# A three-stage decoder kernel: rope work moved to the end of its step in self-attention, and the start of the feed-forward stage moved into the last group of cross-attention

### What is the reference?

```python
x = x + self_attention(layernorm(x))        # 32 heads of 16, 8 key heads, rope, causal, dense with bias
x = x + cross_attention(layernorm(x), ctx)  # 32 heads of 128, 8 key heads, rope, padding mask, Wq Wk Wv Wo
x = x + ffn(layernorm(x))                   # 1792 wide, int4 weights in groups of 128 with scales

def layernorm(x):  return (x - mean(x)) / sqrt(var(x) + 1e-5)
def ffn(x):        return (silu(x @ Wg.T) * (x @ Wu.T)) @ Wd.T      # W = q * scale of its group
def rope(x):       return x * cos + rotate_half(x) * sin
```

### Which lines change?

It has two parts. In the merged stage the high and low halves of the roped queries and keys (`rope_hi`, `rope_lo`) go from the front of a step to behind the evictions, the four masked subtractions of `rope_lo` are cut into two and two over two steps, the output rows of the dense layer go to the front of the evictions and of the products, and most lists of places shift by a step. At the border to the feed-forward stage, a new class `FfnHead` holds its tiles, weights and semaphores, made before cross-attention; the last group of the last key head follows a list of its own, `tail`, in which the root, normalisation, transposition and split of the first twelve tiles and the first four gate and up weight blocks are woven between the transposes, products with the values and output rows that were there. The first transfers of feed-forward weights are issued in that last turn. The feed-forward stage begins with the root of the last four tiles, and the down weights follow each of the two first `h` steps.

```diff
@@ -415,13 +415,13 @@
         UNITS, FIRST = 16, 6
         LN, LN_T = (-10, -10, -9, -8), (-10, -9, -8, -7)
-        PROJ = (-6, -5, -3, 2, 5)
+        PROJ = (-6, -6, -2, 2, 6)
         SPREAD = (-3, -1, 3, 7)
-        V, V_TURN = (-6,), (0,)
-        CT = (0, 1, 3, 5)
-        KEY = (6, 7, 8, 9, 12, 13, 14, 15)
-        VALUE = (5, 6, 7, 8, 11, 12, 14, 15)
-        SPLIT = (1, 2, 3, 4, 5, 6, 7, 8, 9, 9, 10, 10, 11, 12, 13, 14)
+        V, V_TURN = (-5,), (0,)
+        CT = (1, 3, 4, 5)
+        KEY = (7, 8, 9, 10, 12, 13, 14, 15)
+        VALUE = (5, 6, 7, 8, 12, 13, 15, 16)
+        SPLIT = (1, 2, 3, 4, 5, 6, 8, 9, 9, 10, 10, 11, 11, 12, 13, 14)
         CHUNK = [("v", 0, k) for k in range(KT)] + [("k", n) for n in range(4)]
         CHUNK += [("v", 1, k) for k in range(KT)] + [("k", n) for n in range(4, 8)]
         steps = []
...
@@ -444,8 +444,6 @@
             unit("softmax", 0)
             put("ln", LN)
             put("krope", KEY, 2)
-            put("rope_hi", PROJ, 2)
-            put("rope_lo", PROJ, 3)
             put("w", SPLIT)
             unit("dense_out", 17, 4)
             put("lnT_out", LN_T, 1)
...
@@ -456,25 +454,28 @@
             unit("score", -1)
             unit("norm", 3, 8, 2)
+            unit("y_out", 18, 4)
             put("v_turn_out", V_TURN, 1)
             put("cv_out", VALUE, 1)
             put("ck_out", KEY, 1)
             put("v_out", V, 1)
             put("proj_out", PROJ, 1)
-            unit("y_out", 18, 4)
+            put("rope_hi", PROJ, 2)
+            put("rope_lo", PROJ, 3)
+            put("rope_lo_rest", PROJ, 4)
             put("spread", SPREAD)
             put("cs", (1,))
             unit("dense", 16, 4)
+            unit("y", 17, 4)
             put("lnT", LN_T)
             put("ct", CT)
-            put("ct_next", (1, 2, 6, 6))
+            put("ct_next", (2, 4, 6, 6))
             put("v_turn", V_TURN)
             put("cv", VALUE)
             put("ck", KEY)
             put("v", V)
             put("proj", PROJ)
-            unit("y", 17, 4)
         USES = ("lnT", "v", "v_turn", "proj", "dense", "y", "ct", "ck", "cv")
         uses = [x for x in steps if x[0] in USES]
...
@@ -914,14 +915,15 @@
                                                    ALU.add, ALU.mult).then_inc(s_t1.sem, 1)
                     nc.vector.scalar_tensor_tensor(r3(sw[:, o:o + GT]), r3(sw[:, o:o + GT]), bias_s, b3(m["sin_a"]),
                                                    ALU.add, ALU.mult).then_inc(s_t2.sem, 1)
-                if kind == "rope_lo" and n > 0:
+                if kind in ("rope_lo", "rope_lo_rest") and n > 0:
                     o, j = 0, n - 1
                     v.wait_ge(s_rh.sem, s_rh.at(i, n))
-                    for h in range(HPG):
+                    for h in ((0, 1) if kind == "rope_lo" else (2, 3)):
                         last = nc.vector.scalar_tensor_tensor(head(qm_l, j, h), batches(t1[:, o:o + GT]),
                                                               m["hmask"][:, h:h + 1], head(qm_h, j, h),
                                                               ALU.mult, ALU.subtract)
-                    last.then_inc(s_ql.sem, 1)
+                    if kind == "rope_lo_rest":
+                        last.then_inc(s_ql.sem, 1)
                 if kind == "softmax":
                     o = (n % 2) * 512
                     p3 = psS[n % 2][:, :].rearrange("p (c k) -> p c k", k=S)
...
@@ -1000,24 +1002,26 @@
 class Rstd:
-    def __init__(self, nc, ctx, m, tag):
-        self.nc, self.mv, self.rstd, self.stats = nc, m["mv"], m["rstd"], m["stats"]
+    def __init__(self, nc, ctx, m, tag, parts=((0, TILES),)):
+        self.nc, self.mv, self.rstd, self.stats, self.parts = nc, m["mv"], m["rstd"], m["stats"], parts
         self.s_var, self.s_sqrt, self.s_rstd = (Signal(nc, ctx, f"{tag}_{n}") for n in ("var", "sqrt", "rstd"))
     def aggregate(self, v, t):
         self.nc.vector.bn_aggr(self.mv[:, 2 * t:2 * t + 2], self.stats[:, 6 * t:6 * t + 6]).then_inc(self.s_var.sem, 1)
-    def vector(self, v):
-        v.wait_ge(self.s_var.sem, TILES)
-        self.nc.vector.tensor_scalar_add(self.rstd[:, :], self.mv[:, 1:2 * TILES:2], EPS).then_inc(self.s_var.sem, 1)
-        v.wait_ge(self.s_sqrt.sem, 1)
-        self.nc.vector.reciprocal(self.rstd[:, :], self.rstd[:, :]).then_inc(self.s_rstd.sem, 1)
-        v.wait_ge(self.s_rstd.sem, 1)
-
-    def scalar(self, act):
-        act.wait_ge(self.s_var.sem, TILES + 1)
-        self.nc.scalar.activation(self.rstd[:, :], self.rstd[:, :], ACT.Sqrt).then_inc(self.s_sqrt.sem, 1)
+    def vector(self, v, part=0):
+        first, last = self.parts[part]
+        v.wait_ge(self.s_var.sem, last + part)
+        self.nc.vector.tensor_scalar_add(self.rstd[:, first:last], self.mv[:, 2 * first + 1:2 * last:2], EPS).then_inc(self.s_var.sem, 1)
+        v.wait_ge(self.s_sqrt.sem, part + 1)
+        self.nc.vector.reciprocal(self.rstd[:, first:last], self.rstd[:, first:last]).then_inc(self.s_rstd.sem, 1)
+        v.wait_ge(self.s_rstd.sem, part + 1)
+
+    def scalar(self, act, part=0):
+        first, last = self.parts[part]
+        act.wait_ge(self.s_var.sem, last + part + 1)
+        self.nc.scalar.activation(self.rstd[:, first:last], self.rstd[:, first:last], ACT.Sqrt).then_inc(self.s_sqrt.sem, 1)
 class Normalise:
...
@@ -1067,6 +1071,50 @@
             pe.wait_ge(self.s_xl.sem, n)
+NGU, NDN = 4, 2
+EARLY = 12
+
+
+class FfnHead:
+
+
+    def __init__(self, nc, ctx, at, m):
+        XT, WR, F0 = m["XT"], m["WR"], m["F0"]
+        self.xt_h = at("xtf_h", XT, [KT * T], F16)
+        self.xt_l = at("xtf_l", XT + 16, [KT * T], F16)
+        self.wgu = [at(f"wgu{c}", WR + 8 * c, [2 * KT * 256], F16) for c in range(2)]
+        self.q_st = at("q_stage", F0, [(NGU + NDN) * 512], I32)
+        self.s_st = at("s_stage", F0 + 12, [NDN * 512], F32)
+        self.scales = at("gu_scales", m["FR"] + 1, [2 * 16], F32)
+        self.w_in = [Signal(nc, ctx, f"f_w_in{c}", 2 if c < NGU else 4, 16, base=1) for c in range(NGU + NDN)]
+        self.scales_in = [Signal(nc, ctx, f"f_scales_in{c}", 1, 16, base=1) for c in range(2)]
+        self.s_wgu = Signal(nc, ctx, "f_wgu", 2 * NGU, base=1)
+        self.rstd = Rstd(nc, ctx, m, "f_ln", ((0, EARLY), (EARLY, TILES)))
+        self.norm = Normalise(nc, ctx, m, self.xt_h, self.xt_l, at("xn_f", F0 + 32, [2 * D], F32), None, "f_ln")
+        self.io, self.nc = m["io"], nc
+
+    def load_scales(self, sp, i, chunk):
+        sp.dma_start(self.scales[:, chunk * 16:(chunk + 1) * 16],
+                     self.io["gu_scales"][:, bass.ds(i * 32 + chunk * 16, 16)]).then_inc(self.scales_in[chunk].sem, 16)
+
+    def load(self, sp, i, chunk, c):
+        o, io = slice(c * 512, (c + 1) * 512), self.io
+        if c < NGU:
+            q, k = ("gate_q", "up_q")[c // 2], 2 * (c % 2)
+            sp.dma_start(self.q_st[:, o].rearrange("p (k n) -> p k n", k=2),
+                         io[q].rearrange("(k p) n -> p k n", p=P)[:, k:k + 2, bass.ds(i * 512 + chunk * 256, 256)]).then_inc(self.w_in[c].sem, 16)
+        else:
+            d = slice((c - NGU) * 512, (c - NGU + 1) * 512)
+            sp.dma_start(self.q_st[:, o], io["down_q"][bass.ds(i * 512 + chunk * 256 + (c - NGU) * P, P), :]).then_inc(self.w_in[c].sem, 16)
+            sp.dma_start(self.s_st[:, d], io["down_s"][bass.ds(i * 4 + chunk * 2 + (c - NGU), 1), :].rearrange("a n -> (a n)").partition_broadcast(P)
+                         ).then_inc(self.w_in[c].sem, 16)
+
+    def first_weights(self, act, c):
+        act.wait_ge(self.w_in[c].sem, self.w_in[c].at(0, 0))
+        self.nc.scalar.activation(self.wgu[0][:, c * 512:(c + 1) * 512], self.q_st[:, c * 512:(c + 1) * 512],
+                                  ACT.Copy).then_inc(self.s_wgu.sem, 1)
+
+
 def tiles_through(first, last):
     out = []
...
@@ -1156,13 +1205,22 @@
             def turn(i, more):
                 for tg in range(GROUPS):
-                    for kind, g_, n in section(tg, more):
+                    for kind, g_, n in section(tg, more) if more or tg < GROUPS - 1 else tail:
                         step(i, kind, g_, n, more)
             with eng.Fori(0, G - 1) as i:
                 turn(i, True)
             turn(G - 1, False)
+        L = GROUPS - 1
+        tail = [("N", L, 1), ("f_rstd", 0, 0), ("T", L, 0), ("f_ln", 0, 0), ("f_lnT", 0, 0), ("f_ln", 0, 1), ("PV", L, 0), ("f_lnT", 0, 1),
+                ("T", L, 1), ("f_ln_lo", 0, 0), ("f_ln_lo", 0, 1), ("f_ln", 0, 2), ("f_lnT", 0, 2), ("f_ln", 0, 3), ("f_lnT", 0, 3),
+                ("f_ln_lo", 0, 2), ("PV", L, 1), ("f_ln_lo", 0, 3)]
+        for y in range(4):
+            t = 4 + 2 * y
+            tail += [("f_ln", 0, t), ("f_ln", 0, t + 1), ("Y", L, y), ("f_lnT", 0, t), ("f_lnT", 0, t + 1),
+                     ("f_ln_lo", 0, t), ("f_ln_lo", 0, t + 1), ("f_w", 0, y)]
+
         def q_event(i, tg, h):
             return (i + 1, h) if tg == GROUPS else (i, tg * HPG + h)
...
@@ -1217,10 +1275,24 @@
```

(94 more changed lines are left out.)

### What did one profiled run look like?

One profiled execution on the slowest core, in us unless ns is written; L12 is line 12 of the kernel. 1 busy time (PEld: TensorE's weight loads), 2 busy tenths in 40 slices (PEclk: granted clock), 3 DMA queues, 4 the chain that ended last, 5 costly groups with the idle time before them and its releaser, 6 DMA issues. The chain is left out here.

```text
span 1982.8 us, 36021 instructions
## 1 busy us (share of the span) xinstructions
PE 1796.9 (91%) x12048; PEld 1335.4 (67%) x12048; DVE 1173.6 (59%) x1873; ACT 1117.9 (56%) x2844; POOL 859.7 (43%) x662
## 2 busy tenths in 40 slices
PE   4579889879898689999999999999999969999998
PEld 3367667667676467777777777777777735555555
DVE  6345555564554455545555555555456568877786
ACT  2355656556554255656556655566555456666664
POOL 0225325335234144544445444554435326666664
PEclk9679899899898899999999999999999979999999
DMA  6122212222222210201111111102010021111102
GB/s 239 41 76 91 97 59 88 92 70 77 89 75 95 87 33 22 64 11 48 37 42 42 32 42 42 42 11 63 21 42 23 0 87 42 43 42 42 42 0 86
DMA packets 101543, 113.00 MB, mean 57 GB/s; under 512 B 11969, under 2 KB 69953, under 8 KB 100801
## 3 DMA queue, kind: packets, MB, share of 16 engines
q1 hardware_dynamic: 96448, 110.18, 17.5%
q10 hardware_dynamic: 4992, 1.48, 0.3%
HBM read 87.52 MB, written 24.12 MB: 56 GB/s over the span
## 5 line engine op out<-in xcount | busy, mean ns | idle before, releaser
L1328 ACT ACTIVATE pr_x<-psX,mx_x 128x64 f32<-128x64 f32 x512 | 152.9, 325 | 220.3 <-DVE mx_x L1401 220.3
L1369 POOL TENSOR_TENSOR pr_x<-pr_x,rinv_x 128x512 f32<-128x512 f32 x64 | 66.9, 1046 | 401.7 <-DVE rinv_x L1407 401.7
L114 PE MATMUL psX<-xtx_h,wq_h 128*128 128x512 f32 x512 | 213.9, 418 | 3.9 <-issue 3.9
L1360 POOL TENSOR_TENSOR swx<-swx,sinx 128x512 f32<-128x512 f32 x128 | 173.6, 1357 | 93.7 <-ACT swx L1311 91.8
L114 PE MATMUL psX<-wo_h,ot_h 128*128 128x512 f32 x512 | 206.1, 403 | 0.0
L115 PE MATMUL psX<-xtx_l,wq_h 128*128 128x512 f32 x512 | 201.6, 394 | 0.0
L116 PE MATMUL psX<-xtx_h,wq_l 128*128 128x512 f32 x512 | 201.6, 394 | 0.0
L115 PE MATMUL psX<-wo_l,ot_h 128*128 128x512 f32 x512 | 200.2, 391 | 0.0
L116 PE MATMUL psX<-wo_h,ot_l 128*128 128x512 f32 x512 | 199.5, 390 | 0.0
L1363 POOL TENSOR_TENSOR t1x<-t1x,swx 128x512 f32<-128x512 f32 x128 | 179.8, 1405 | 18.7 <-POOL swx L1360 0.4
L1595 PE MATMUL psF<-xtf_h,wgu 128*128 128x512 f16 x448 | 173.6, 387 | 7.3 <-issue 2.8
(11 more groups left out here) (203 smaller groups left out, 4991.3 us busy)
## 6 DMA issues: line engine op xcount, KB each, us to landing
w_raw<-in_wv SPq DMA_DIRECT2D x32, 256.0 KB, 3.1
w_raw<-in_wk SPq DMA_DIRECT2D x32, 256.0 KB, 2.9
v_scratch<-v_out SPq DMA_DIRECT2D x32, 256.0 KB, 2.9
k_scratch<-k_out SPq DMA_DIRECT2D x32, 256.0 KB, 2.5
stage_x<-in_wq SPq DMA_DIRECT2D x32, 256.0 KB, 2.7
k_x<-k_scratch SPq DMA_DIRECT2D x32, 256.0 KB, 3.5
v_x<-v_scratch SPq DMA_DIRECT2D x32, 256.0 KB, 3.6
stage_x<-in_wo SPq DMA_DIRECT2D x32, 256.0 KB, 2.6
```

The costliest lines, as they stand in the source:

```text
L114: nc.tensor.matmul(out, wh, xh, start=first, stop=False)
L1328: last = nc.scalar.activation(pr[:, o:o + S], psS[n][:, c * S:(c + 1) * S], ACT.Exp, bias=mx[:, n * 8 + c:n * 8 + c + 1], accum_out=sums[: ...
L1360: nc.gpsimd.tensor_tensor(sw[:, o:o + GT], sw[:, o:o + GT], sinx[:, c:c + GT], ALU.mult).then_inc(s_t2.sem, 1)
```

### How fast was the old version?

| what | before |
|---|---|
| median of 3 runs | 1975.15 us (1974.63 to 1982.47) |
| profiled execution: time, span | 1984.56 us, 1982.8 us |
| mean granted clock of TensorE | 0.944 |
| busy: PE / DVE / ACT / POOL | 91% / 59% / 56% / 43% |

### Did it help?

Run time went down by 1.6%.

| what | before | after |
|---|---|---|
| median of 4 runs | 1974.89 us | 1946.55 us (1939.61 to 1948.36) |
| ratio of the times, 95% interval | | 0.9842 [0.9807, 0.9877] |
| profiled execution: time, span | 1984.56 us, 1982.8 us | 1945.02 us, 1943.2 us |
| mean granted clock of TensorE | 0.944 | 0.958 |

The kernel became faster by 1.6% by the ratio, which is 31 us; the two medians lie 28 us apart. The profiled execution of before took 9.7 us more than its median, so the two traces lie 39.6 us apart, and differences read from them are on the large side.

The account below looks back on a forecast made before the run. At the border no engine's rate was taken to bind: TensorE waits for a chain of VectorE, transpose, ScalarE and VectorE. About 11 us there plus 6 us in the merged stage gave about 17 us, 1958 us, range 1938 to 1978.

Parts of the forecast that it names:

- rope work behind the evictions brings the other low halves earlier: Merged stage: with rope work behind them, low halves TensorE waits for come earlier, 1.5 us in each of four turns.
- the merged stage's term: Merged stage of self-attention: earlier low halves from VectorE shorten TensorE's waits, 6 us gained over four turns.
- The border: Last added cross-attention row to third gate-and-up eviction round: 42.5 us, 21 stay, 10 come back, about 11 us gained.
- what comes back in the last group of cross-attention: Last group of cross-attention: 5 us more for slower output tiles, 5 us for root and four tiles ahead of them.
- The way to the other side: Merged stage: later rope work delays queries and keys, or bank order stalls TensorE, 7 us per turn; 1992 us, slower 0.15.

### Why the prediction came out on the right side, and where its sum was off

**The main cause of the 28 us.** More than half of the gain lies in the merged stage of self-attention, not at the border to the feed-forward stage. With only the merged stage changed the kernel took 0.9885 [0.9857, 0.9913] of the time before, 23 us less (17 to 28); with only the border changed 0.9943 [0.9923, 0.9963], 11 us less (7 to 15). Within the merged stage, the gain comes from where VectorE makes the low halves of the roped queries: behind the evictions of a step, and one step later. Four runs with the new lists of places and whole, undivided low halves separate the two; each has the same four subtractions in one block, four times in a turn, early (the third step after the projection) or late (the fourth). In front of the step and early the kernel took 1975.3 us, 0.998 [0.9963, 0.9997]. At its end and early: 1975.83 us, 0.9979 [0.9963, 0.9995]. In front and late: 1996.94 us, 1.0104 [1.0079, 1.0129], slower by 21 us. At its end and late: 1948.64 us, 0.9872 [0.9841, 0.9902], 25 us faster. Neither alone does it. The cut of the block into halves, which the change makes, is only its way to move part of the work a step later: undivided and late is no slower than the changed merged stage, and halves in front of the step gained nothing (1.0018 [0.9994, 1.0041]).

**The forecast that rope work behind the evictions brings the other low halves earlier** named the right place and an incomplete reason. With the new lists, rope work in front does hold up the split of the transposed probabilities on VectorE: TensorE waited 16.1 us for it in three turns when the rope work stood whole in front, against 3.0 us in the changed merged stage. But in the kernel before, with its old lists, that wait was only 3.6 us, and with the block moved to the end of the same step it fell to 2.7 us without making the kernel any faster (1975.83 against 1975.3 us). VectorE does its list in order: the profile shows the row maximum of the next step starting as soon as the block of subtractions ends (maximum at 372.63 us, right behind a block of 2.73 us that began at 369.99). The Trainium skill says the same in "PSUM — Partial Sum Buffer", section "Engine vs sequencer instructions": the queues of ScalarE, VectorE and GpSimd are strict first in, first out; this trace agrees. So moving the block to the end of its step only puts it ahead of the next step's maximum. The prediction did not look at which maximum, and so missed that it takes the later step as well.

**The size of the merged stage's term, 6 us, is the step that was off; it measured 23 us** (17 to 28; by the traces of the kernels with one part changed the stage ended 16.5 us earlier, 635.6 against 652.1 us). The measured 1946.55 us lies within the range of 1938 to 1978 us, and most of its distance of 11 us from the forecast 1958 us is this term. It was taken from TensorE's listed waits for VectorE, 11.4 us for the dense layer's input and 9.6 us behind the keys' cosine term. The first fell to 2.9 us, but most of it (9.8 us) lay behind the third of the four turns, where the stage became no shorter (141.6 us before, 142.6 after); the second did not fall (14.0 us, in shorter pieces). The gain was in the turns, and what the list of waits leaves out there is the clock. In the second turn TensorE was idle for 15.4 us before and for 15.4 us after, and the turn still went from 140.1 to 134.7 us, because the same products took 119.3 instead of 124.7 us at a granted clock of 0.95 instead of 0.91. The traces of the kernels with one part changed show much the same: in the second and third turn together the new merged stage took 9.4 us less than the old one, 6.8 us of it busy time and 2.6 us idle time. The clock is not all of it: with the undivided block last, going one step later took 4.2 us of idle time and 2.6 us of busy time out of the second turn.

Around one stall before the change the clock looked like this (same columns as in the tables of turns: stretch, length, busy us of PE, PEld, DVE, ACT, POOL, granted clock, DMA share, GB/s):

```profile
352.83:356.83 4.00, 1.27 (x3) 1.11 (x4) 4.00 (x7) 0.47 (x1) 0.05 (x1) 0.74 0.46 151
356.83:360.83 4.00, 4.00 (x11) 2.97 (x11) 1.79 (x3) 2.14 (x4) 2.46 (x2) 0.50 0.01 4
360.83:364.83 4.00, 4.00 (x61) 3.19 (x60) 1.43 (x6) 3.85 (x7) 0.02 (x1) 0.91 0.23 85
364.83:368.83 4.00, 4.00 (x19) 3.26 (x18) 1.58 (x3) 2.27 (x9) 2.57 (x2) 1.00 0.30 98
```

TensorE was busy for only 1.27 us of the first stretch; in the second it worked without a pause at 0.50, the lower of its two levels, 1.2 GHz, and got through 11 products, where the fourth shows 19 at the upper one, 2.4 GHz. So this stall, 3.2 us long, was paid a second time behind it. The Trainium skill, "TensorE: Matmul & The Clock Gate", section "Part 1: The HAM clock gate", puts it so: "the default state is throttled, and activity releases the throttle". The trace agrees in kind, but the length of a stall does not tell its price here. Before the change a stall of 1.5 us was followed by slow products (the product that ended the stall, with the idle time ahead of it, and the clock):

```profile
317.29 0.77 PE L114 MATMUL psA<-xta_h,wv_h 128*128 128x512 f32 x1 [1.53 <-DVE xta_l L893]
```

```profile
316.83:320.83 4.00, 3.54 (x9) 2.85 (x10) 2.89 (x5) 1.88 (x4) 3.86 (x4) 0.57 0.66 195
```

In the changed kernel one of 2.4 us was not:

```profile
299.30 0.47 PE L114 MATMUL psA<-xta_h,wqk_h 128*128 128x512 f32 x1 [2.43 <-DVE xta_l L894]
```

```profile
295.76:299.76 4.00, 1.57 (x7) 1.02 (x7) 1.98 (x3) 3.96 (x11) 2.26 (x2) 1.00 0.16 58
299.76:303.76 4.00, 4.00 (x20) 3.25 (x19) 3.59 (x4) 0.38 (x1) 3.86 (x4) 1.00 0.47 139
```

The second turn had five stretches at the lower level before the change and three after, at the same total of idle time. A forecast from waits alone misses this; why there are fewer is not shown.

**The border was forecast well.** From the last added output row to the third round of gate-and-up evictions the prediction left 21 us of 42.5; it became 20.4. For what comes back in the last group of cross-attention it took 10 us, half for the slower output tiles and half for the work ahead of them; that was 7.5 us, 2.7 for the tiles (every 3.6 us and not every 4.0, over three intervals) and 4.8 ahead of them. So 14.6 us by the two traces and 11 us (7 to 15) by the run of the border alone, against 11 forecast.

**The way to the other side exists, but not by the mechanism that was named, and not in this change.** The prediction saw a slower kernel, 1992 us, if late rope work delayed queries and keys, or the new order of banks made TensorE wait, some 7 us in each turn. With the queries' low halves late but in front of the step the second turn took 146.1 us instead of the 140.1 before, and the kernel 1996.94 us. That this is close to 1992 us is luck: TensorE's largest wait there was not for queries or keys but for the low halves of the stage's input, which VectorE makes behind the block, 15.6 us in three turns. A delay of the keys came up in another run: with the keys' low half a step later too, TensorE waited 17.7 us in three turns for their copies, and the kernel was still 16 us faster than before. The same late work at the end of the step, with the keys left where they were, gave 1948.64 us.

**What stays open.** Why the later step has room for the block is not settled. The earlier block stands ahead of a unit of softmax that ScalarE does in eight exponentials, the later one ahead of a unit that VectorE subtracts and ScalarE exponentiates at once; that this decides it is only argued. Whether the gain also needs the new lists of places is not shown, since no run had rope work last with the old ones. How large the merged stage's share is, is known only roughly, since executions differ: the same merged stage of before ended at 662.2 us in one trace and 652.1 us in another.

### What carries over to other kernels?

Where engines work through fixed lists, ask for each auxiliary block which critical operation of the same engine stands right behind it: moving the same four subtractions (2.7 us where nothing slowed them) by one place or one step was worth between 21 us lost and 25 us gained here. Do not price a change of order by the list of TensorE's waits alone: one wait can fall and others take its place, and the granted clock of the stretch decides how long the same products take. The two parts of this change sat in different stages; the term of the one could be forecast from milestones (the border, within 4 us), that of the other hardly from totals of waits (the merged stage, off by a factor of about three to four).

### What did the runs show of the hardware?

The granted clock of one and the same turn differs from execution to execution: the first turn of the old merged stage took 136.7 us at a clock of 0.84 in the profile of the kernel before, and 130.7 us at 0.88 in the profile of the kernel with only the border changed. So a stage is better compared over several executions than between two traces. A switch of ScalarE's function tables was short: in the new last group its load for the square root took 1.28 us, and the copy of transposed probabilities that stands behind it in ScalarE's list started 1.41 us after the load began:

```profile
1542.82 1.28 ACT L1024 ACT_TABLE_LOAD   x1
...
1544.23 0.58 ACT L1413 ACTIVATE pt_x<-psX 128x512 f32<-128x512 f32 x1
```
